# Sorting 4,096 scores per partition by odd-even merges instead of bitonic ones

**Trace summary.** One profiled execution on the slowest core, in us unless ns is written; L12 is line 12 of the kernel. 1 busy time (PEld: TensorE's weight loads), 2 busy tenths in 40 slices (PEclk: granted clock), 3 DMA queues, 4 the chain that ended last, 5 costly groups with the idle time before them and its releaser, 6 DMA issues.

```text
span 923.8 us, 15108 instructions
## 1 busy us (share of the span) xinstructions
PE 751.8 (81%) x3342; PEld 370.4 (40%) x3342; DVE 821.9 (89%) x1366; ACT 587.2 (64%) x1106; POOL 633.9 (69%) x555
## 2 busy tenths in 40 slices
PE   5688988679999999999999800001699999999998
PEld 3344545434444444444444300001245444444543
DVE  5899999769999999999999997997788888888874
ACT  2468787679999999999999800000355454455443
POOL 0235555559999999999999900000388888888986
PEclk9879999779999999999999955555699999999999
DMA  7310000015444445555544506600378898889840
GB/s 241 120 36 1 0 0 0 1 62 207 200 200 199 202 202 204 204 205 204 204 203 199 203 9 191 263 0 0 100 255 295 276 304 277 281 288 293 269 146 23
DMA packets 61664, 151.77 MB, mean 164 GB/s; under 512 B 6406, under 2 KB 27974, under 8 KB 61126
## 3 DMA queue, kind: packets, MB, share of 16 engines
q1 hardware_dynamic: 52646, 146.78, 44.1%
q10 hardware_dynamic: 8992, 4.71, 1.7%
HBM read 76.23 MB, written 71.30 MB: 160 GB/s over the span
## 4 chain that ended last, share of the span: by engine, by line
DVE 56%; PE 33%; issue 5%; ACT 3%; DMA 1%; DVEq 0%; POOL 0%; POOLq 0%; SPq 0%; ACTq 0%
DVE sort_a L707 9%; DVE high_banks L712 8%; DVE high_banks L710 8%; DVE sort_a L708 8%; PE low_banks L1302 6%; PE high_banks L1274 6%; PE high_banks L1279 4%; PE high_banks L1281 4%; PE high_banks L1280 4%; PE low_banks L1148 3%; DVE high_banks L720 1%; DVE high_banks L718 1%; DVE sort_c L613 1%; DVE sort_a L715 1%; DVE sort_a L716 1%
## 5 line engine op out<-in xcount | busy, mean ns | idle before, releaser
L307 POOL TENSOR_TENSOR sort_b<-sort_a,sort_b 128x512 f16<-128x512 f32 x192 | 227.0, 1211 | 161.2 <-ACT sort_b L1068 159.1
L462 POOL TENSOR_TENSOR h_ring<-h_ring,s_scan 128x512 f32<-128x512 f32 x256 | 325.4, 1278 | 11.5 <-ACT h_ring L1040 5.6
L1068 ACT ACTIVATE sort_b<-sort_a 128x512 f16<-128x512 f32 x192 | 113.9, 624 | 134.6 <-DVE sort_a L912 124.2
L1034 ACT ACTIVATE s_scan<-low_banks,par 128x512 f32<-128x512 f32 x256 | 176.0, 687 | 1.0
L1040 ACT ACTIVATE h_ring<-low_banks,par 128x512 f32<-128x512 f32 x256 | 176.0, 687 | 0.6
L1302 PE MATMUL low_banks<-sort_c,sel 128*128 (+1 forms) x256 | 98.3, 386 | 10.0 <-DVE sort_c L853 5.6
L1202 PE MATMUL low_banks<-h_hi,up_hi 128*128 (+1 forms) x256 | 97.5, 381 | 0.7 <-ACT scores L1015 0.7
L1203 PE MATMUL low_banks<-h_lo,up_hi 128*128 (+1 forms) x256 | 97.5, 381 | 0.0
L1204 PE MATMUL low_banks<-h_hi,up_lo 128*128 (+1 forms) x256 | 97.3, 380 | 0.0
L1202 PE MATMUL low_banks<-h_hi,gate_hi 128*128 (+1 forms) x256 | 97.3, 380 | 0.0
L1203 PE MATMUL low_banks<-h_lo,gate_hi 128*128 (+1 forms) x256 | 97.3, 380 | 0.0
(11 more groups left out here) (237 smaller groups left out, 1417.4 us busy)
## 6 DMA issues: line engine op xcount, KB each, us to landing
gated_up<-h_ring SPq DMA_DIRECT2D x128, 512.0 KB, 2.6
h_ring<-gated_up SPq DMA_DIRECT2D x32, 512.0 KB, 4.2
h_hi<-gated_up SPq DMA_DIRECT2D x32, 512.0 KB, 4.4
h_lo<-gated_up SPq DMA_DIRECT2D x32, 512.0 KB, 4.7
xres<-in_x SPq DMA_DIRECT2D x32, 128.0 KB, 2.4
up_hi<-gated_up SPq DMA_DIRECT2D x8, 512.0 KB, 4.2
up_lo<-gated_up SPq DMA_DIRECT2D x8, 512.0 KB, 5.0
gate_hi<-gated_up SPq DMA_DIRECT2D x8, 512.0 KB, 5.4
```

The costliest lines, as they stand in the source:

```text
L307: ops.tensor_tensor(act_lo[:, k % RING, :], act[:, k % RING, :], act_hi[:, k % RING, :], ALU.subtract).then_inc(done, 1)
L462: nc.gpsimd.tensor_tensor(h, h, silu_up[:, k % 4, :], ALU.mult).then_inc(gated_up, 1)
L1034: A(silu_up[:, k % 4, :], bank[k % 2][:], ACT.Silu, bias=bup_c[:, k:k + 1], scale=1.0 / W_SCALE).then_inc(silu_done, 1)
```

**Old kernel.**

| | before |
|---|---|
| median of 3 runs | 924.49 us (924.0 to 924.55) |
| profiled execution | 925.59 us, span 923.8 us |
| busy | TensorE 751.8 us (81%), VectorE 821.9 (89%), ScalarE 587.2 (64%), GpSimd 633.9 (69%) |
| chain that ended last | VectorE 56%, TensorE 33%, issue 5% |
| 360 to 500 us, busy of 140 | TensorE 140.00, VectorE 138.76, ScalarE 139.25, GpSimd 137.32 |
| 520 to 540 us, busy of 20 | TensorE 7.26, VectorE 19.86, ScalarE 7.99, GpSimd 9.30 |
| 540 to 560 us, busy of 20 | TensorE 0, VectorE 19.82, ScalarE 0, GpSimd 0 |

**Computes.**

```python
def _grouped_routing_scores(router_scores):
    T, En = router_scores.shape          # 8192, 64
    Tq = T // G                          # G = 64
    budget = Tq * K
    order = jnp.argsort(-router_scores, axis=0)
    sorted_vals = jnp.take_along_axis(router_scores, order, axis=0)
    group_score = sorted_vals.reshape(Tq, G, En).sum(axis=1)
    _, top_flat = jax.lax.top_k(group_score.reshape(-1), budget)
    ...
    fs = jnp.where(mask, router_scores, 0.0)
    return fs / (fs.sum(axis=-1, keepdims=True) + 1e-06)
router_scores = jax.nn.softmax(xt @ Wr + br, axis=-1)
fs = _grouped_routing_scores(router_scores)
...
h = jax.nn.silu(up) * gate * fs[:, :, None]
```

**Modification.** The sort merges by Batcher's odd-even scheme. A merge of blocks of n begins with one exchange of all columns, then compares PSUM's column p with SBUF's column p - k for k = n/4, n/8, ..., 2, so that k columns of every block have no partner and stay as they are. The SBUF side alternates between two halves of `sort_a`; columns that a step did not write are copied by `move` in every second step. The last step of a merge, k = 1, puts the values in order of place, and the blocks of the next size are made from an even run (left in PSUM, written in place from the top down) and an odd run (to SBUF). Every step but those of the last merge is issued in two parts. The exchanges after the swap read blocks of consecutive columns instead of every second column. The three helpers for the bitonic patterns go.

```diff
@@
-            at = {b: b - 1 for b in range(1, log)}
-            place, here, there = 0, side[0], side[1]
-            mine, other = scores[:, 0:HALF // 2], scores[:, HALF // 2:HALF]
-            for k in range(log):
-                for bit in range(k, -1, -1):
-                    if (k, bit) == (log - 1, 0):
-                        break
-                    follows = bit - 1 if bit > 0 else k + 1
-                    q = at.pop(follows)
-                    at[bit] = q
...
-                    mine, other = high_banks[:], here
+            def best(out, a, b, better):
+                order.add(V.tensor_tensor(out, a, b, ALU.max if better else ALU.min))
+            def move(dst, src):
+                order.add(V.tensor_copy(dst, src))
+            def settle(back=0):
+                dve.wait_ge(sort_step, order.n - back)
+            psum, here, there = high_banks[:], side[0], side[1]
+            quarter = [scores[:, k * HALF // 4:(k + 1) * HALF // 4] for k in range(4)]
+            for half, runs in ((psum, quarter[0:2]), (here, quarter[2:4])):
+                v = half.rearrange("p (r w) -> p r w", w=2)
+                for w in range(2):
+                    best(v[:, :, w], *runs, w == 0)
+            settle()
+            for size in range(2, log + 1):
+                n, merges = 1 << size, HALF >> size
+                width = n // 2
+                parts = [slice(0, merges // 2), slice(merges // 2, merges)] if merges > 1 else [slice(0, 1)]
+                back = len(parts) - 1
+                def block(v):
+                    return v.rearrange("p (b c) -> p b c", c=width)
+                for part in parts:
+                    best(block(there)[:, part], block(psum)[:, part], block(here)[:, part], False)
+                for part in parts:
+                    settle(back)
+                    best(block(psum)[:, part], block(psum)[:, part], block(here)[:, part], True)
+                here, there = there, here
+                waiting = here
+                k = n // 4
+                while k > 1:
+                    for part in parts:
+                        settle(back)
+                        best(block(there)[:, part, 0:width - k], block(psum)[:, part, k:], block(here)[:, part, 0:width - k], True)
+                    if waiting is not there:
+                        fresh = slice(width - k, width - k // 2)
+                        move(block(there)[:, :, fresh], block(waiting)[:, :, fresh])
+                    for part in parts:
+                        settle(back + (1 if waiting is not there else 0))
+                        best(block(psum)[:, part, k:], block(psum)[:, part, k:], block(here)[:, part, 0:width - k], False)
                     here, there = there, here
-            halves = [sorted_in[:, k * HALF // 2:(k + 1) * HALF // 2] for k in range(2)]
-            V.tensor_tensor(halves[0], mine, other, ALU.max).then_inc(sorted_halves, 1)
-            V.tensor_tensor(halves[1], mine, other, ALU.min).then_inc(sorted_halves, 1)
+                    k = k // 2
+                settle()
+                if size == log:
+                    break
+                def runs_of(v):
+                    return v.rearrange("p (r a c) -> p r a c", a=2, c=width)
+                (even, odd), (even_s, odd_s) = ([runs_of(v)[:, :, k] for k in range(2)] for v in (psum, here))
+                last_s = runs_of(waiting)
+                sbuf_out, psum_out = (v.rearrange("p (r c) -> p r c", c=n) for v in (there, psum))
+                if waiting is there:
+                    move(even_s[:, :, width - 1], last_s[:, :, 0, width - 1])
+                    settle()
+                else:
+                    move(sbuf_out[:, :, n - 1], last_s[:, :, 1, width - 1])
+                best(sbuf_out[:, :, 1:n - 2:2], odd[:, :, 1:], odd_s[:, :, 0:width - 1], True)
+                best(sbuf_out[:, :, 2:n - 1:2], odd[:, :, 1:], odd_s[:, :, 0:width - 1], False)
+                move(sbuf_out[:, :, 0], odd[:, :, 0])
+                top, low = width - 1, width // 2
+                while top > 0 and (low >= width // 8 or top <= 2):
+                    if top > low:
+                        settle(1 if low == width // 2 else 0)
+                        best(psum_out[:, :, 2 * low + 2:2 * top + 1:2], even[:, :, low + 1:top + 1], even_s[:, :, low:top], False)
+                        if low == width // 2:
+                            settle(1)
+                            move(psum_out[:, :, n - 1], even_s[:, :, width - 1])
+                            settle(1)
+                        else:
+                            settle()
+                        best(psum_out[:, :, 2 * low + 1:2 * top:2], even[:, :, low + 1:top + 1], even_s[:, :, low:top], True)
+                    elif low == width // 2:
+                        settle()
+                        move(psum_out[:, :, n - 1], even_s[:, :, width - 1])
+                    top, low = low, low // 2
+                if top > 0:
+                    aside = sort_c[:, 0:HALF // n * top].rearrange("p (r c) -> p r c", c=2 * top)
+                    best(aside[:, :, 0::2], even[:, :, 1:top + 1], even_s[:, :, 0:top], True)
+                    best(aside[:, :, 1::2], even[:, :, 1:top + 1], even_s[:, :, 0:top], False)
+                    settle()
+                    move(psum_out[:, :, 1:2 * top + 1], aside)
+                settle()
+                here, there = there, here
+            cut = HALF // 4
+            move(sorted_in[:, 0:1], psum[:, 0:1])
+            best(sorted_in[:, 1:2 * cut:2], psum[:, 1:cut + 1], here[:, 0:cut], True)
+            settle()
+            V.tensor_tensor(sorted_in[:, 2:2 * cut:2], psum[:, 1:cut], here[:, 0:cut - 1], ALU.min).then_inc(sorted_halves, 1)
+            move(sorted_in[:, HALF - 1:HALF], waiting[:, HALF // 2 - 1:HALF // 2])
+            best(sorted_in[:, 2 * cut + 1:HALF - 2:2], psum[:, cut + 1:], here[:, cut:HALF // 2 - 1], True)
+            settle()
+            V.tensor_tensor(sorted_in[:, 2 * cut:HALF - 1:2], psum[:, cut:], here[:, cut - 1:HALF // 2 - 1], ALU.min
+                            ).then_inc(sorted_halves, 1)
             dve.wait_ge(sorted_halves, 2)
             src = sorted_in
@@
             src, dst = merged_in, src
             for step in range(log - (G.bit_length() - 1)):
-                v = src[:].rearrange("p (u n a) -> p u n a", u=1 << step, a=2)
-                w = dst[:].rearrange("p (u a n) -> p u a n", u=1 << step, a=2)
-                exchange((v[:, :, :, 0], v[:, :, :, 1]), (w[:, :, 0, :], w[:, :, 1, :]))
+                v, w = (t[:].rearrange("p (u a n) -> p u a n", u=1 << step, a=2) for t in (src, dst))
+                exchange((v[:, :, 0, :], v[:, :, 1, :]), (w[:, :, 0, :], w[:, :, 1, :]))
                 src, dst = dst, src
             blocks = src[:].rearrange("p (q g) -> p q g", g=G)
             work = dst
```

More of the change, by code:

```diff
@@ L234, in adaln_kernel @@
         side = [sort_a[:, k * HALF // 2:(k + 1) * HALF // 2] for k in range(2)]
[L236 to L248, removed]
         DEEPEST = 7
@@ L686, in exchange @@
                 dve.wait_ge(sort_step, order.n)
-            at = {b: b - 1 for b in range(1, log)}
-            place, here, there = 0, side[0], side[1]
-            mine, other = scores[:, 0:HALF // 2], scores[:, HALF // 2:HALF]
-            for k in range(log):
-                for bit in range(k, -1, -1):
-                    if (k, bit) == (log - 1, 0):
-                        break
-                    follows = bit - 1 if bit > 0 else k + 1
-                    q = at.pop(follows)
-                    at[bit] = q
[L700 to L721, removed]
-                    mine, other = high_banks[:], here
-                    here, there = there, here
```

**Outcome.** The edit hardly moved the run time (-0.22%).

The changed kernel takes 922.65 us (median of 12 runs, 921.73 to 923.41) against 924.63 us before (12 runs, 924.0 to 925.37): ratio 0.9978, 95% interval 0.9969 to 0.9987, a gain of 2.0 us where 12 were forecast.

The account below looks back on a forecast made before the run. The prediction took VectorE's sort as the bound: 43 us saved on elements, less 12 for instructions and waits and 17 for moves, gives 14, trimmed to 12 us for waits among short instructions. It forecast 912.5 us, between 903 and 928.

Parts of the forecast that it names:

- The path: From 193.70 to 559.97 us VectorE's sort alone sets the pace; its change reaches the end one for one, gains to some 20 us.
- The comparisons: In the sort, 41,000 fewer elements remove 43 us; 34 more instructions and some 90 waiting ones add 12 us.
- The 8 us for waits: In the new sort, some 90 comparing instructions wait for the one just ahead, at 0.09 us more each.
- The moves: In the new sort, 68 moves of about 11,000 elements in all add 14 to 20 us, 17 in the sum.
- The rival that was named: In the sort, 68 moves wait for busy GpSimd, losing 0.5 us each, 34 us; kernel about 943 us; slower 0.19.
- The price of a move: For each VectorE move in the sort, 0.13 us plus 0.5 to 1.04 ns per element.

**Why the prediction was right in its path and wrong in its size.**

The forecast was 912.5 us, 12 us faster; measured were 922.65 and 2.0 us. The time lay within the stated range of 903 to 928, in part by luck: the comparisons gained 8 us more than forecast, which hid part of the 20 us that the moves cost beyond their price.

**The path: right.** The prediction said that VectorE's sort sets the pace and that what it gains reaches the end one for one. The sort went from 366.3 to 364.6 us, and with the 40 copies within SBUF rewritten as minima it went to 348.2 us: 18.1 us gained in the sort, 18.3 in the kernel's median. It also said that this holds up to some 20 us, as long as TensorE's products are done by then. With these copies left out the sort gained 29.9 us and the kernel 27.9. What held the end back were the transfers that swap the two halves of the tokens: they queued behind spills of the gated products to HBM, which waited for GpSimd, and started 3.0 us after the sort instead of 0.75.

**The comparisons: right in kind, gain too small.** The forecast was 41,000 elements fewer, 43 us, less 12 us for 34 more instructions and some 90 that wait for the one just ahead: 31 us net. Measured: 39.1 us. At 1.04 ns an element, the 344 comparing instructions cost 0.109 us each beyond their elements, and the 310 of the old sort 0.110. The 8 us for waits were the error, for they were charged to the new sort alone. A wait does cost time: in the old sort an instruction that started only after the one ahead had ended took 0.20 us beyond its elements, the others 0.07. But the old sort had 99 such instructions and the new one 78 among its comparisons, and the 0.11 us was the mean of twenty instructions of which seven had waited, so it held the waits already.

**The moves: the step that failed.** The 68 moves, VectorE's copies of columns that a step leaves without a partner or that only change place, were put at 14 to 20 us, as 0.13 us each plus 0.5 to 1.04 ns an element, with no term for a wait. They took 37.4 us. Their own work was sized well: 8.0 us for 28 (27 of them with PSUM at one end) and 8.8 us for the 40 within SBUF once GpSimd's product was cut to 8 of 512 columns, 16.8 us in all. What is missing is 20.6 us in which the 40 copies within SBUF stood behind GpSimd. This is the main cause of the outcome: the comparisons gain 39.1 us, the moves take 37.4 of them back, and 20.6 of that is waiting. Three measurements show it. An eight-element copy takes 1.06 us while a GpSimd instruction runs and ends 0.03 us after it, and 0.16 us when GpSimd is idle. With GpSimd's product cut to 8 columns the kernel takes 902.1 us, while the kernel with the old sort and the same cut takes 924.1, as before. With the 40 moves made as minima against a PSUM operand, GpSimd working as ever, the kernel takes 906.3 us.

**The rival that was named.** The way to a slower kernel was that the moves wait for GpSimd, at 0.5 us for each of 68, for a time of 943 us (its own sum, 924.5 - 14 + 34, gives 944.5). The mechanism was the right one, and 0.5 us the right size (0.52 measured), but it holds for the 40 copies within SBUF alone, and the bill was written into the unlikely case instead of the sum.

**The trace of before had it.** The nearest row for a move was a one-input operation on 512 elements within SBUF, six times, 814 ns on average. The price of a move makes 0.39 to 0.66 us of 512 elements, less than that row, and the prediction does not say where the rest comes from. One more of the same form stood in the same answer, VectorE's groups of the kernel before by shape, 640 to 924 us:

```profile
L827 DVE TENSOR_SCALAR sort_c<-scores,rc 128x512 f32<-128x512 f32 x1 | 0.5, 485 | 0.0
```

VectorE's timeline of the kernel before, 691.5 to 693 us, has one of the slow six:

```profile
691.83 0.82 DVE L827 TENSOR_SCALAR sort_c<-scores,rc 128x512 f32 x1
```

and GpSimd's, 690 to 694 us, has what ran beside it:

```profile
688.96 3.40 POOL L307 TENSOR_TENSOR sort_b<-sort_a,sort_b 128x512 f16<-128x512 f32 x3 [0.27 <-ACT sort_b L1068]
```

GpSimd's stretch ends at 692.36, 0.54 us after the operation starts, and the operation 0.28 us after that. All six look like this; while the seventh ran, at 666.1 us, GpSimd was idle. The longer time was thus not a slower rate but the fast one behind a wait. A wait does not grow with the elements, so it weighs most on the many small copies. The other row that the price rests on, a copy of one element at 143 ns, hid this: it takes 0.14 us even where a GpSimd instruction has 1.03 us left.

The Trainium skill, "SBUF — State Buffer", section "SBUF: two separate sides", states that VectorE and GpSimd share a pair of SBUF ports as an exclusive lock held for a whole instruction, which a VectorE operation needs in a two-port mode, or with two SBUF inputs against a GpSimd operation that reads SBUF. This case's trace agrees: 37 of 38 copies outlast the GpSimd instruction in which they start. The Trainium skill, "VectorE: DVE Perf Modes", section "What auto-detection actually checks", lets a two-port mode engage only where a single source and the destination lie in SBUF. The trace agrees here too: the moves with PSUM at one end take 0.15 to 0.17 us for eight elements beside a busy GpSimd.

**What to carry to other kernels.**

Before adding copies within SBUF to VectorE, look at what GpSimd does at that time: each may wait out a GpSimd instruction, 0.52 us on average here, and 0.95 us in one copy of just two elements. Give such a move a PSUM operand where the data allow it (a minimum with values known to be no smaller): that took this kernel from 922.65 to 906.29 us. And where rows of one shape differ in the trace of before, find out what ran beside the slow ones before taking their mean as a price.

**What else the runs showed of the hardware.**

A step of 16 bytes between float32 elements cost VectorE about half its rate here; a step of 8 bytes cost nothing (the sort's last comparisons write 1,024 elements at such steps in 1.22 us, the mean of the merges' 1,024-element comparisons that write to SBUF). In the merges of size 4 and 8, moves of 512 and 256 elements with steps of 16 and 32 bytes take about twice as long per element as the rest. In VectorE's groups of the kernel after, by shape, 185 to 565 us:

```profile
L682 DVE COPY sort_a<-high_banks 128x512 f32<-128x512 f32 x1 | 1.1, 1118 | 0.0
L682 DVE COPY high_banks<-sort_a 128x512 f32<-128x512 f32 x1 | 1.1, 1101 | 0.0
...
L682 DVE COPY sort_a<-high_banks 128x256 f32<-128x256 f32 x1 | 0.6, 623 | 0.0
```

The copies of 256 elements from `sort_c` to PSUM, in runs of at least eight neighbours, take 428 ns, these 623. It is not GpSimd: with its product on 8 columns the two copies of 512 still take 1,108 and 1,090 ns. In that run the eleven copies of 512 elements within SBUF take 649 and 644 ns in the merges of size 4 and 8, with steps of 16 bytes, and 416 on average in the other nine. The Trainium skill, "SBUF — State Buffer", section "Specifications (TRN2)", has SBUF served in lines of 16 bytes, with two accesses to a line needed for full speed; the trace agrees for SBUF (649 and 644 ns against 416). For the moves between SBUF and PSUM the runs don't tell which end sets the rate.
